# Attention unrolled, products that were overwritten taken out, the four engines' order laid out anew, routing for two units at once

**Profiler page.** The page is one execution under the profiler, slowest core; times in us unless marked ns, Lnnn a source line. Parts: engine busy times, 40 slices in busy tenths (PEclk is TensorE's granted clock), DMA queues, the critical chain, the costliest instruction groups (busy, mean ns, idle before and its releaser), DMA issues. The chain is left out here.

```text
span 880.3 us, 18422 instructions
## 1 busy us (share of the span) xinstructions
PE 688.6 (78%) x5216; PEld 596.5 (68%) x5216; DVE 600.9 (68%) x2203; ACT 543.1 (62%) x1431; POOL 475.7 (54%) x700
## 2 busy tenths in 40 slices
PE   3999998399999618996058888887599999249991
PEld 2788887277787508996047777776477877249990
DVE  2999896258888633776178998893278887525773
ACT  2877874167777416662268888885477776146760
POOL 4466655216666510777456777654146666304775
PEclk9999998599999858998588999999699999569995
DMA  8700000121011146651300000000121111346621
GB/s 281 244 13 20 19 17 16 41 62 41 33 36 36 37 99 177 190 168 34 111 1 1 19 13 13 12 19 19 55 60 37 36 36 37 81 125 183 195 79 34
DMA packets 53134, 60.07 MB, mean 68 GB/s; under 512 B 5984, under 2 KB 43616, under 8 KB 52800
## 3 DMA queue, kind: packets, MB, share of 16 engines
q1 hardware_dynamic: 46192, 43.89, 17.3%
q0 software_dynamic: 5568, 13.54, 4.6%
q10 hardware_dynamic: 1296, 1.71, 0.8%
HBM read 39.28 MB, written 20.89 MB: 68 GB/s over the span
## 5 line engine op out<-in xcount | busy, mean ns | idle before, releaser
L1064 ACT ACTIVATE experts_hh<-experts_ps,experts_wst 128x128 f32<-128x128 f32 x312 | 83.2, 410 | 45.8 <-PE experts_ps L1007 43.5
L1007 PE MATMUL experts_ps<-experts_yT,experts_wst 128*128 128x128 f32 x624 | 78.9, 288 | 4.0 <-ACT experts_yT L1070 4.0
L1007 PEld LDWEIGHTS experts_ps<-experts_yT,experts_wst 128*128 128x128 f32 x624 | 76.8, 204 | 5.0 <-ACT experts_yT L1070 5.0
L728 POOL DMA_INDIRECT scratch_rows<-att_row,att_dest x64 | 65.8, 1029 | 25.0 <-issue 14.6
L1033 PE MATMUL experts_ps<-ffn_w,experts_hh 128*128 x624 | 73.2, 276 | 0.0
L676 ACT ACTIVATE ffn_q_spread<-att_ps,ffn_weights 32x256 f32<-32x256 f32 x128 | 59.6, 465 | 19.6 <-PE att_ps L598 18.2
L1033 PEld LDWEIGHTS experts_ps<-ffn_w,experts_hh 128*128 128x128 f32 x624 | 71.3, 192 | 0.3 <-issue 0.3
L635 PEld LDWEIGHTS att_ps<-att_kT,ffn_q_spread 128*128 128x128 f32 x512 | 60.5, 193 | 12.1 <-issue 9.9
L635 PE MATMUL att_ps<-att_kT,ffn_q_spread 128*128 128x32 f32 x512 | 62.2, 276 | 2.0 <-ACT att_v L682 1.7
L718 POOL TENSOR_SCALAR att_ve<-att_mv 128x2 f32<-128x2 f32 x32 | 10.1, 316 | 81.5 <-DVE att_mv L798 81.5
L686 ACT ACTIVATE ffn_probs_spread<-att_ps 32x256 f32<-32x256 f32 x128 | 47.4, 370 | 6.1 <-PE att_ps L611 4.9
(11 more groups left out here) (266 smaller groups left out, 2294.6 us busy)
## 6 DMA issues: line engine op xcount, KB each, us to landing
experts_wst<-in_w1b_dram SPq DMA_DIRECT2D x34, 322.0 KB, 3.3
experts_row<-scratch_rows SPq DMA_DIRECT2D x78, 128.5 KB, 2.4
att_x<-x SPq DMA_DIRECT2D x64, 64.0 KB
ffn_w1b<-in_w1b_dram SPq DMA_DIRECT2D x1, 2576.0 KB, 15.1
gla_x<-in_x_dram SPq DMA_DIRECT2D x16, 128.0 KB, 4.2
ffn_w<-in_w_dram SPq DMA_DIRECT2D x1, 2048.0 KB, 9.0
x<-gla_x SPq DMA_DIRECT2D x16, 128.0 KB
rk_x<-x_rows SPq DMA_DIRECT2D x16, 128.0 KB, 2.6
```

Source lines behind the costliest of these rows:

```text
L728: G_.indirect_dma_start(F["scratch_rows"], bass.IndirectOffsetOnAxis(ap=dest[dj][:, t:t + 1], axis=0), row[dj][:, t, :], None).then_inc(s_ ...
L1007: last = nc.tensor.matmul(hh_ps[j][:, P * f:P * f + P], wst[n % STAGES][j][:, P * f:P * f + P], yT[:, j, :], start=True, stop=True)
L1064: last = nc.scalar.activation(hh[k][:, j, f, :], hh_ps[j][:, P * f:P * f + P], ACT.Relu, bias=w[j][:, DF + f:DF + f + 1])
```

**Starting point.**

| | before |
|---|---|
| median of 3 executions | 880.57 us (879.0 to 881.59) |
| profiled execution: time, span | 882.16 us, 880.3 us |
| mean granted TensorE clock | 0.893 |
| busy over the span: TensorE, VectorE, ScalarE, GpSimd | 688.6, 600.9, 543.1, 475.7 us |
| first attention, about | 170 to 315 us of the span |
| second attention, about | 620 to 765 us of the span |

**Reference program.**

```python
def ffn_layer(x):                       # x: S=16, B=256, D=128
    h = layer_norm(x)
    q, k, v = split(h @ Wqkv.T + bqkv)  # four heads of 32
    att = softmax(q k^T / sqrt(32))     # over the 16 sequences, for each token position
    r = h + (att v) @ Wo.T + bo
    y = layer_norm(r) * g1 + be1
    idx = argmax(y @ Wg.T)              # one of 8 experts per token: the routing
    out = W2[idx] @ relu(W1[idx] @ y)   # done behind the attention, by blocks of 128 rows per expert
    ...
```

**Change tried.** The hardware loop and its written-out ends become plain Python loops over all units, so that every instruction is written out and every wait is for a constant. The two `warm` products of each step go. On each of the four engines the pieces of work stand in another order and lag by other numbers of units (VectorE up to 7 behind the first piece, GpSimd up to 8). VectorE's and GpSimd's step counters become one semaphore per result. The routing runs once for two units, on tiles of four times 8 columns, with ten small products in place of four per unit. The one-hot in float goes, the bfloat16 one is used in its place. Four row buffers replace two. All loads of x are issued at once, each unit with its own semaphore.

The order of the pieces within one pass n of each engine, with the lag of the unit in brackets (unit n - lag; a star marks pieces for every second pass):

| engine | order |
|---|---|
| TensorE | transposes of y (5), transposes of the probabilities (3), scores (2), logits (5), probabilities x v (3), k and v (1), transposes of h (0), mask (1), product with Wo (3), q (0), ranks (5)* |
| ScalarE | hT (0), kT (1), x into the row (5), v (1), yT (4), spread of the probabilities (2), spread of q (0), oT (2), exp (1) |
| GpSimd | rstd of r (5), rstd of x (0), row stores (8), h + bo (2) |
| VectorE | probabilities (4), ranks (7)*, r (5), rank chosen (7)*, stats of x (0), stats of r (5), base (7)*, r scaled (5), h (1), maximum of scores (3), dest (7)*, logits' maximum and comparison (6)*, scores less maximum (3), index product (6)*, token (5), index minimum (6)*, y into the row (5), one-hot (6)*, sum of exp (3), inverse (3) |

```diff
-    FILL = 1
+    AT_ONCE = 2
+    TILES_AT_ONCE = AT_ONCE * CT
+    ROWS_HELD = 4
...
+        row, = each("row", [P, CT, ROW], F32, ROWS_HELD)
...
-            for n in range(-3, 3):
-                body(n, n % 2, [n + k >= 0 for k in range(-1, 4)])
-            with eng.Fori(0, (UNITS - 6) // 2) as i:
-                for k in range(2):
-                    body(2 * i + k + 3, (k + 1) % 2, [True] * 5)
-            for n in range(UNITS - 3, UNITS + 1):
-                body(n, n % 2, [n + k < UNITS for k in range(-1, 4)])
...
+            for u in range(UNITS):
                 for t in range(CT):
+                    sp.dma_start(x[:, u * CT + t:u * CT + t + 1, :], by_tile[u * CT + t:u * CT + t + 1]).then_inc(s_x[u], 16)
...
+            for n in range(UNITS + 5):
...
-                    warm(pt_ps, FILL)
...
-                    warm(s_ps, FILL)
...
+                if 0 <= n - 5 < UNITS and (n - 5) % 2:
+                    u = n - 5
+                    pe.wait_ge(s_oh, u // 2 + 1)
+                    nc.tensor.matmul(rank_ps[:, 0:8 * TILES_AT_ONCE], strict16[:, :], oh16[u // 2 % 2][:, :, :], start=True, stop=False, skip_group_check=True)
+                    for t in range(TILES_AT_ONCE):
+                        for later in range(t + 1, TILES_AT_ONCE + 1):
+                            last = nc.tensor.matmul(rank_ps[:, 8 * later:8 * later + 8], ones16[:, :], oh16[u // 2 % 2][:, t, :], start=False,
+                                                    stop=(t + 1 == TILES_AT_ONCE), skip_group_check=True)
+                    last.then_inc(s_rank, 1)
...
+                if 0 <= n - 8 < UNITS:
+                    u = n - 8
+                    pool.wait_ge(s_dest, u // 2 + 1)
+                    pool.wait_ge(s_xc, u + 1)
+                    for t in range(CT):
+                        at = u % 2 * CT + t
+                        last = G_.indirect_dma_start(F["scratch_rows"], bass.IndirectOffsetOnAxis(ap=dest[u // 2 % 2][:, at:at + 1], axis=0),
+                                                     row[u % 4][:, t, :], None)
+                        last.then_inc(s_scat[u % 4], 16)
...
-                    V.tensor_tensor(oh[dj][:, :, :], index, spread(em[dj]), ALU.is_equal)
-                    V.tensor_tensor(oh16[dj][:, :, :], index, spread(em[dj]), ALU.is_equal).then_inc(s_oh, 1)
...
+                    V.tensor_tensor(oh16[u // 2 % 2][:, :, :], index, spread(em[u // 2 % 2]), ALU.is_equal).then_inc(s_oh, 1)
```

More of the change, by code:

```diff
@@ L478, in ffn_attention @@
         sem = PhaseSemaphores(nc, ctx, tag)
-        each = lambda name, shape, dt=F32: [sb(f"{name}{j}", shape, dt) for j in range(2)]
+        each = lambda names, shape, dt=F32, count=2: ([sb(f"{name}{j}", shape, dt) for j in range(count)]
+                                                      for name in names.split())
         x = sb("x", [P, TILES, D])
@@ L483, in ffn_attention @@
         strict16, ones16, mask, pads = F["strict16"], F["ones16"], F["mask"], F["pads"]
[L484 to L488, removed]
-        qx, ptx = F["q_spread"], F["probs_spread"]
[L490 to L498, removed]
+        sst, st = each("sst st", [P, CT, 6])
+        smv, mv = each("smv mv", [P, CT, 2])
+        sve, srs, ve, rst = each("sve srs ve rst", [P, CT])
+        h, hb, v, oT, r, rg = each("h hb v oT r rg", [P, CT, P])
+        hT, kT, yT = each("hT kT yT", [P, 256])
+        mx, su, rs = each("mx su rs", [P, 8])
+        sd, ex, pr = each("sd ex pr", [P, 8, 32])
+        qx, ptx = F["q_spread"], F["probs_spread"]
+        row, = each("row", [P, CT, ROW], F32, ROWS_HELD)
+        lmx, em = each("lmx em", [P, TILES_AT_ONCE])
+        eq, ei, rk, rsel = each("eq ei rk rsel", [P, TILES_AT_ONCE, EXPERTS])
+        oh16, = each("oh16", [P, TILES_AT_ONCE, EXPERTS], BF16)
+        dest, = each("dest", [P, TILES_AT_ONCE], I32)
+        base, = each("base", [P, EXPERTS])
         ps = ctx.enter_context(nc.psum_tensor(tag + "ps", [P, 8, 512], F32))
@@ L509, in ffn_attention @@
[L509 to L514, removed]
@@ L534, in store_pads @@
+        s_x = [sem(f"x_loaded{u}") for u in range(UNITS)]
+        s_scat = [sem(f"scattered{k}") for k in range(ROWS_HELD)]
         def store_pads(eng, experts):
@@ L567, in _ @@
         def _(pe):
[L568 to L578, removed]
-                    for t in range(CT):
[L580 to L583, removed]
-                    for t in range(CT):
[L585 to L591, removed]
+            for n in range(UNITS + 5):
+                if 0 <= n - 5 < UNITS:
+                    u = n - 5
+                    pe.wait_ge(s_y, u + 1)
+                    for t in range(CT):
+                        last = nc.tensor.transpose(yT_ps[:, P * t:P * t + P], row[u % 4][:, t, 0:D], C["ident"])
+                    last.then_inc(s_yTt, 1)
+                if 0 <= n - 3 < UNITS:
+                    u = n - 3
+                    pe.wait_ge(s_pr, u + 1)
+                    for t in range(CT):
+                        last = nc.tensor.transpose(pt_ps[:, P * t:P * t + P], pr[u % 2][:, 4 * t:4 * t + 4, :], C["ident"])
+                    last.then_inc(s_pTt, 1)
+                if 0 <= n - 2 < UNITS:
+                    u = n - 2
+                    pe.wait_ge(s_kT, u + 1)
+                    pe.wait_ge(s_mk, u + 1)
+                    for pair in range(8):
+                        last = nc.tensor.matmul(s_ps[:, 32 * pair:32 * pair + 32], qx[u % 2][:, 2 * pair:2 * pair + 2, :, :],
+                                                kT[u % 2][:, 32 * pair:32 * pair + 32], start=False, stop=(pair == 7), skip_group_check=True)
+                    last.then_inc(s_sc, 1)
+                if 0 <= n - 5 < UNITS:
+                    u = n - 5
+                    pe.wait_ge(s_yT, u + 1)
+                    if u >= 2:
+                        pe.wait_ge(s_bs, (u - 2) // 2 + 1)
@@ L592, in body @@
                     for t in range(CT):
-                        last = nc.tensor.matmul(lg_ps[:, 8 * t:8 * t + 8], yT[dj][:, P * t:P * t + P], wg,
-                                                start=True, stop=True)
+                        at = 8 * (u % 2 * CT + t)
+                        last = nc.tensor.matmul(lg_ps[:, at:at + 8], yT[u % 2][:, P * t:P * t + P], wg, start=True, stop=True)
                     last.then_inc(s_lg, 1)
[L596 to L603, removed]
@@ L647, in body @@
                             rows = slice(32 * hd, 32 * hd + 32)
[L648 to L650 removed]
+                            probs = ptx[u % 2][:, t, :, :].rearrange("p k (l h q) -> p (k l) h q", l=2, h=4)[:, :, hd, :]
+                            last = nc.tensor.matmul(pv_ps[rows, P * t:P * t + P], v[u % 2][:, t, rows], probs, start=True, stop=True)
@@ L651, in body @@
                     last.then_inc(s_pv, 1)
-                if has_c:
-                    pe.wait_ge(s_y, c + 1)
-                    for t in range(CT):
-                        last = nc.tensor.transpose(yT_ps[:, P * t:P * t + P], row[cj][:, t, 0:D], C["ident"])
-                    last.then_inc(s_yTp, 1)
-            bodies(pe, body)
+                if 0 <= n - 1 < UNITS:
+                    u = n - 1
+                    if u > 0:
+                        pe.wait_ge(s_vv, u)
+                    nc.tensor.matmul(k_ps, wk, hT[u % 2][:, :], start=True, stop=True)
+                    for t in range(CT):
+                        last = nc.tensor.matmul(v_ps[:, P * t:P * t + P], hT[u % 2][:, P * t:P * t + P], wv, start=True, stop=True)
+                    last.then_inc(s_kv, 1)
@@ new lines, in _ @@
+                if n < UNITS:
+                    u = n
+                    pe.wait_ge(s_h, u + 1)
+                    for t in range(CT):
+                        last = nc.tensor.transpose(hT_ps[:, P * t:P * t + P], h[u % 2][:, t, :], C["ident"])
+                    last.then_inc(s_hTt, 1)
+                if 0 <= n - 1 < UNITS:
+                    u = n - 1
+                    if u > 0:
+                        pe.wait_ge(s_sd, u)
+                    nc.tensor.matmul(s_ps, C["ident"], mask[:, :, :], start=True, stop=False, skip_group_check=True).then_inc(s_mk, 1)
@@ new lines, in _ @@
+                if 0 <= n - 3 < UNITS:
+                    u = n - 3
+                    pe.wait_ge(s_oT, u + 1)
+                    for t in range(CT):
+                        last = nc.tensor.matmul(mha_ps[:, P * t:P * t + P], oT[u % 2][:, t, :], wo, start=True, stop=True)
+                    last.then_inc(s_mha, 1)
+                if n < UNITS:
+                    u = n
+                    pe.wait_ge(s_hT, u + 1)
+                    nc.tensor.matmul(q_ps, wq, hT[u % 2][:, :], start=True, stop=True).then_inc(s_q, 1)
@@ new lines, in _ @@
+            act.preload_act_table_set(EXP_LN)
+            for n in range(UNITS + 5):
+                if n < UNITS:
+                    u = n
+                    act.wait_ge(s_hTt, u + 1)
+                    A(hT[u % 2][:, :], hT_ps, ACT.Copy).then_inc(s_hT, 1)
```

(151 more changed lines are left out.)

251 lines of the change are left out of this document (57 added, 194 removed).

**Estimate beforehand.** TensorE was taken to bound the kernel at 7.57 us per unit; 6.4 us after the change saves 18.7 us per call, less the end's cost about 16 net, 32 for two calls: 848 us, between 830 and 868.

**After the run.** The kernel now needs 3.7% less time.

The changed kernel takes 847.24 us (median; 844.43 to 848.24) beside 879.79 us for the kernel before. The ratio is 0.9625, 95% interval 0.9593 to 0.9656: 32.5 us faster.

The account below looks back on a forecast made before the run.

Parts of the forecast that it names:

- TensorE sets that pace: Steady middle of the attention: TensorE, busy 58.58 of 60 us, sets the 7.57 us per unit.
- The padding, counted at 1.0 us per unit: TensorE: removing both overwritten products, 10.2 of 60 us by modelled ends, was counted as 1.0 us saved per unit.
- The wait ahead of the probabilities' transposes: TensorE's weight load there waits 4.0 us in 60 for VectorE; the new order fills it, 0.5 us per unit.
- Six more small products per two units: TensorE: these added products were to give back about 0.2 us.
- Routing for two units, counted at 0.8 us per unit off VectorE: VectorE: nine instructions halved and one dropped, some 0.8 us per unit off 6.3, so 5.5.
- 6.4 us per unit: Attention pace forecast: TensorE needs about 6.2 us, with waits among three engines between 5.5 and 6.2 us.
- 18.7: Forecast saving in us per call in the attention: 16 units at 1.17 us each.
- The end of each call, counted at 3 us: Call's end: four row stores instead of two give back 2.0 us, the longer skew 1 us.
- The way to the other side: Attention without padding: gaps on TensorE let its clock fall, about 905 us; chance of slower 0.10.

**Why the prediction was right in its number and wrong in its reason.**

The prediction was 848 us, between 830 and 868; the time was 847.24. It is right in its number by luck: its main reason is wrong, and errors in its terms cancel.

**The main cause is the order of work.** With the whole change made but the two overwritten products (the padding) put back, the kernel took 851.66 us, 27.7 us below the 879.39 us of the kernel before beside it: a pass, the time per unit, of 6.77 us in place of 7.56 with the same padding. In the old order each pass ran through rings of waits, chains in which each piece waits for the one before and which lead from one unit to the next. Three were found, of nearly the same length: over VectorE and GpSimd (7.51 us from one maximum of the scores to the next), over VectorE and TensorE, and over ScalarE and TensorE. Shortening the first alone (the two square roots exchanged on GpSimd) left the time at 881.90 us, the first two (one padding product moved besides) at 881.34, all three (the scores no longer waiting for the copy of v) brought 872.08. That is 7.2 of the 27.7 us; that the other 20 come of such waits too is argued from the order, not shown. In the new order a unit's pieces lie one to several passes apart, these rings span more than one pass, and TensorE's own products set the pace: 5.94 us at full clock, 6.77 with two products more, and TensorE busy all the time in both.

**"TensorE sets that pace" was the step that failed.** The prediction took TensorE's busy 58.58 of 60 us for a bound. The old order without its padding, where the clock was full, left TensorE idle for 4.2 of 25 us and still took 7.56 us per unit and more; with all products kept and the three rings shortened it took 7.29 to 7.41. The padding, 10.2 of the 60 us, had filled time in which TensorE would have waited. The weight loads, busy 47.48 of the same 60 us, showed the room: 79%, against 91% (36.45 of 40) in the new order with the same padding. The Trainium skill says as much in "Trainium Kernel Development and Optimization", section "Performance Expectations": matmul busy time is a poor measure of the distance to roofline, the share of weight loads a better one. This case's windows agree: at 98% matmul busy time and 79% weight loads the pass still had 0.8 us to give.

**The padding, counted at 1.0 us per unit.** Between the new order with it and the new order without it lie 4.4 us (851.66 to 847.24), 0.14 us per unit. In the new order, where TensorE does set the pace, taking it out shortens a full-clock pass from 6.77 us (mean of 6.61 and 6.93) to 5.94, near the 1.0 forecast, but then the clock falls in places and takes most of that back. In the old order taking it out cost 20 us.

**The smaller terms on TensorE.** The wait ahead of the probabilities' transposes, counted at 0.5 us per unit, did go (0.2 us in a window of 50 us, in place of 4.0 us in 60). "Six more small products per two units" is a miscount: the kernel now runs eleven for two units (one with the triangle, ten with the ones) in place of eight, three more; from the start of the first to the start of the product behind them it takes 0.28 us per pair, against twice 0.10 before.

**Routing for two units, counted at 0.8 us per unit off VectorE.** VectorE's busy time fell by 20.3 us, 0.6 per unit. Giving VectorE its old count of instructions back, by ten instructions on constants per pair of units, left the time at 843.37 us, with two falls of the clock fewer. The saving lies on an engine that does not set the pace; what of it reaches the time is an estimate of at most some 2 us (two falls of 1.6 us fewer, and both attentions together only 1.7 us shorter).

**6.4 us per unit.** The mean was 6.2 and 6.1 us in the two attentions. It is made of steady passes of 5.94 to 6.13 us, a few shorter ones at the start, and seven falls of the clock that cost about 1.6 us each (a pass of 7.62 beside one of 5.98), 11 us in all. So the steady part gave 20.3 and 21.9 us where 18.7 were forecast each time, by a path with other terms: the pass at full clock was far shorter than the 6.4 us forecast, and the falls of the clock, for which that number had no term, brought the mean close to it.

**The end of each call, counted at 3 us.** From the last copy of hT to the experts' first product it took 5.0 us more in both calls (38.6 to 43.7 us). In the first call the last routing's row stores begin 1.1 us later behind that copy (26.1 us in place of 25.0); there are four in place of two, 4.8 us in place of 2.5, as foreseen; and from their end to the experts' first product 12.8 us pass in place of 11.1, a term that the prediction did not have and whose cause is open.

Together 20.3 + 21.9 - 5.0 - 5.0 = 32.2 us of the 34.3 us between the spans of the two profiled executions (880.3 and 846.0 us); the other 2.1 us lie outside these stretches, ahead of the first attention and among the experts. The forecast had 2 x 18.7 - 2 x 3, 31.4 us; measured are 42.2 - 10.0, so two errors of 4 to 5 us nearly cancel.

**The way to the other side, a clock that falls without padding, came about in part.** The prediction expected gaps on TensorE to let the clock fall and 905 us if they did. The old order without padding, which has such gaps, did go to 899.89 us with the clock down to 0.72; but that is another kernel than the one forecast, so that the two times lie close is chance. In the new order the falls took about 11 us of the gain, and the profile shows no gap on TensorE ahead of them.

What stays open: unrolling, one semaphore per result, the four row buffers and the early loads were not tried apart from the order, so strictly the 27.7 us belong to all of them and the routing for two units together. The trace of the kernel before speaks against most of them. Its fourth and fifth units run in steps that are written out in full, and the pass between them is as long as those in the loop:

```profile
196.33 0.38 ACT L668 ACTIVATE att_hT<-att_ps 128x256 f32<-128x256 f32 x1
...
203.89 0.38 ACT L668 ACTIVATE att_hT<-att_ps 128x256 f32<-128x256 f32 x1
```

That is 7.56 us, and 7.62 in the second attention. No wait for a row buffer is listed in either attention, and waits for loads of x stand only ahead of the first units (3.2 us in the first attention before the change, 3.5 after it). For the semaphores the trace settles nothing.

**What to carry to other kernels.**

A busy engine in an in-order pipeline is a bound only if its work is needed: take padding out of the count, and look at what each engine waits for in turn around the pass. Where several rings of waits have nearly the same length, shortening one can bring nothing (881.90 us), and two nothing (881.34 us), until the third goes too (872.08 us). Here spreading a unit over several passes did far more: with the same padding it brought the pass to 6.77 us. Take out padding only with the row of the granted clock beside the time: the same two products were worth 20 us in one order and cost 4.4 us in the other.

**What the runs showed of the hardware.**

TensorE's granted clock fell from full (2.4 GHz) to half (1.2 GHz) in a stretch where the engine shows no idle time at all (60.00 of 60 us busy). Between the first rank product at 205.03 us and the fall at about 208.1 us TensorE had run ranks, transposes, scores, logits and values, products of 8 to 128 columns each with a weight load of its own. All seven falls of the changed kernel's steady stretches, the five of the kernel with VectorE's routing work refilled and the one of the kernel with wide rank products come in the product with v or within 0.4 us behind it, at the end of this run of short products. With two products of 256 columns more per unit the clock stayed full from 180 to 280 us, and with four wide rank products in place of ten narrow ones six of seven falls were gone. What exactly sets them off is open, since one came ahead of any rank product of its attention. The Trainium skill ("TensorE: Matmul & The Clock Gate", section "A second HAM failure mode: psum-queue depth-cycling") describes, for bf16 products 512 columns wide that cycle through PSUM banks, a clock that goes back and forth because the engine idles briefly between groups of matmuls; here, with other products, it goes back and forth too, but the profile, in which the ends of products are modelled, shows no such idling.
